# Batch 0 loaded and normalised by itself, its queries evicted by two engines, its values in a bank of their own

**Profile.** How to read it: one execution, slowest core, us unless ns; L and a number is a source line. 1 busy time by engine, 2 the same in 40 slices (tenths; PEclk the granted TensorE clock), 3 DMA queues, 4 the chain that set the end, 5 groups by cost and what they waited for, 6 DMA issues and landing times.

```text
span 248.9 us, 5616 instructions
## 1 busy us (share of the span) xinstructions
PE 232.9 (94%) x2117; PEld 191.0 (77%) x2117; DVE 189.4 (76%) x474; ACT 125.4 (50%) x297; POOL 142.6 (57%) x213
## 2 busy tenths in 40 slices
PE   7597999999999999999799999999999999999991
PEld 2464777686867675779699978888887889999990
DVE  3486979798789855799779528999999976767654
ACT  2367576858586776545553677433683422111100
POOL 3857476868494959865877891222436663444301
PEclk9999999999999999999989999999999999999997
DMA  6996000000000017430000000000000000000011
GB/s 165 390 350 185 4 3 3 3 3 0 3 3 0 4 38 303 144 111 3 1 0 3 0 4 0 1 0 0 3 1 0 0 3 0 21 24 21 24 40 44
DMA packets 9210, 11.84 MB, mean 48 GB/s; under 512 B 864, under 2 KB 8032, under 8 KB 9184
## 3 DMA queue, kind: packets, MB, share of 16 engines
q1 hardware_dynamic: 8896, 11.21, 13.5%
q10 hardware_dynamic: 288, 0.27, 0.6%
HBM read 10.43 MB, written 1.05 MB: 46 GB/s over the span
## 4 chain that ended last, share of the span: by engine, by line
PE 67%; DVE 11%; POOL 9%; ACT 5%; issue 5%; DMA 1%; POOLq 0%; ACTq 0%; DVEq 0%
PE ps L1226 10%; PE ps L1228 10%; PE ps L1227 10%; PE ps L1366 7%; PE ps L1236 6%; PE ps L1440 5%; PE ps L1329 3%; PE ps L1350 3%; POOL pT L448 2%; PE ps L1313 2%; ACT xnT L606 2%; PE ps L1463 2%; PE ps L1510 1%; PE ps L1572 1%; ACT qT_hi L641 1%
## 5 line engine op out<-in xcount | busy, mean ns | idle before, releaser
L448 POOL TENSOR_SCALAR_AFFINE_SELECT pT<-pT 128x512 f32<-128x512 f32 x32 | 23.7, 765 | 24.9 <-ACT pT L650 24.9
L1366 PE MATMUL ps<-kv,toep 128*128 128x288 f32 x96 | 30.0, 422 | 0.2 <-ACT Y L663 0.2
L573 POOL TENSOR_TENSOR hT_lo<-gs,hT_hi 128x512 fp32r<-128x512 f32 x9 | 12.2, 1355 | 30.3 <-ACT hT_hi L803 30.3
L921 DVE TENSOR_REDUCE negmax<-ps 128x4 bf16<-128x512 f32 x32 | 19.9, 683 | 1.8 <-PE ps L1285 1.8
L663 ACT COPY Y<-ps 128x320 f32<-128x320 f32 x32 | 14.4, 448 | 13.3 <-PE ps L1366 13.2
L650 ACT ACTIVATE pT<-ps 128x512 f32<-128x512 f32 x32 | 17.3, 601 | 4.6 <-PE ps L1313 4.6
L1366 PEld LDWEIGHTS ps<-kv,toep 128*128 128x128 f32 x96 | 16.2, 189 | 4.3 <-issue 1.8
L798 ACT ACTIVATE gs<-ps 128x512 f32<-128x512 f32 x16 | 9.6, 600 | 19.6 <-PE ps L1228 19.6
L568 POOL TENSOR_TENSOR rstd<-var,power 128x1 f32<-128x1 f32 x8 | 4.4, 549 | 25.4 <-DVE var L1180 25.4
L853 ACT CAST cT_hi<-ps 128x512 fp32r<-128x512 f32 x8 | 4.7, 586 | 27.8 <-PE ps L1572 27.8
L1226 PE MATMUL ps<-down_hi,hT_lo 128*128 128x256 f32 x64 | 18.2, 284 | 0.0
(11 more groups left out here) (218 smaller groups left out, 738.7 us busy)
## 6 DMA issues: line engine op xcount, KB each, us to landing
toep<-in_L_xattn_ssm_kernel SPq DMA_DIRECT2D x4, 512.0 KB, 9.4
kk<-in_ctx SPq DMA_DIRECT2D x1, 1152.0 KB, 9.7
gate_sb<-in_L_ffn_gate_w SPq DMA_DIRECT2D x1, 1024.0 KB, 5.1
up_sb<-in_L_ffn_up_w SPq DMA_DIRECT2D x1, 1024.0 KB, 8.4
down_sb<-in_L_ffn_down_w SPq DMA_DIRECT2D x1, 1024.0 KB, 5.6
out<-y_out SPq DMA_DIRECT2D x8, 128.0 KB, 1.7
x_sb<-in_x SPq DMA_DIRECT2D x1, 768.0 KB, 11.1
deT<-in_L_ffn_down_embed SPq DMA_DIRECT2D x1, 512.0 KB, 7.1
```

What stands on the lines that cost most here:

```text
L448: nc.gpsimd.affine_select(out=pT[:, r, :, :, :].rearrange("p t e q -> p (t e) q"), in_=pT[:, r, :, :, :].rearrange("p t e q -> p (t e) q") ...
L573: nc.gpsimd.tensor_tensor(hT_lo[:, m, 512 * g:512 * (g + 1)], gs[:, u % 3, :], hT_hi[:, m, 512 * g:512 * (g + 1)], ALU.subtract).then_inc( ...
L921: V.tensor_reduce(negmax[:, r, 0:KC * 2], sc_ps[:, r, :].rearrange("p (h k) -> p h k", k=P), AX.X, ALU.max, negate=True).then_inc(s["max_r ...
L1366: last = M(conv_ps.rearrange("p (b n) -> p b n", n=NPR)[:, :, 0:NU], toep[:, h, d * P:(d + 1) * P], kv[:, h // 2 % 2, k, h % 2, :, :, :].r ...
```

**Timings so far.**

- time, median of 3: 249.14 us (249.12 to 250.46)
- profiled execution, its own time: 250.62 us
- profiled execution, span: 248.9 us
- TensorE busy: 232.9 us (94%)
- VectorE busy: 189.4 us (76%)
- ScalarE busy: 125.4 us (50%)
- GpSimd busy: 142.6 us (57%)
- chain that ended last: TensorE 67%, VectorE 11%, GpSimd 9%, ScalarE 5%

**Reference program.**

```python
mu = jnp.mean(X, axis=-1, keepdims=True)
var = jnp.mean(jnp.square(X - mu), axis=-1, keepdims=True)
Xn = (X - mu) * jax.lax.rsqrt(var + EPS) * ln_g + ln_b
Q = split_heads(Xn @ Wq + bq)
K = split_heads(Xn @ Wk + bk)
V = split_heads(Xn @ Wv + bv)
scores = jnp.einsum('bhqd,bhkd->bhqk', Q, K) / jnp.sqrt(jnp.float32(D_HEAD))
scores = jnp.where(causal, scores, jnp.float32(-jnp.inf))
A = jax.nn.softmax(scores, axis=-1)
```

**Patch.** The first transfer brings batch 0 alone; batch 1 comes in a transfer of its own behind the three weights. The statistics, the power and the normalisation of batch 0 are done by themselves, those of batch 1 later. TensorE runs 12 matmuls on ones instead of 15. The two chunks of batch 0's queries go to two PSUM banks, 5 and 6; VectorE evicts the chunk in bank 5 and ScalarE that in bank 6, with a bias that VectorE has multiplied by the head selection. The values of batch 0 go to bank 7 and no longer wait for the queries' eviction; the first convolutions, which use bank 7, wait for the values' eviction.

```diff
-    WARM = 15
+    WARM = 12
...
-            sp.dma_start(x_sb[:, 0:2, :], xr[:, 0:2, :]).then_inc(s["loaded_x0"], 16)
+            sp.dma_start(x_sb[:, 0:1, :], xr[:, 0:1, :]).then_inc(s["loaded_x0"], 16)
             for n, w in (("k", wk), ("q", wq), ("v", wv)):
                 sp.dma_start(w_sb[n][:, :, :], chunks(w)).then_inc(s[f"loaded_w{n}"], 16)
+            sp.dma_start(x_sb[:, 1:2, :], xr[:, 1:2, :]).then_inc(s["loaded_x01"], 16)
...
             pool.wait_ge(s["var1_ready"], 1)
-            nc.gpsimd.tensor_tensor(rstd1[:, 0:2], var1[:, 0:2], power[:, 0:2], ALU.pow).then_inc(s["rstd1_ready"], 1)
+            nc.gpsimd.tensor_tensor(rstd1[:, 0:1], var1[:, 0:1], power[:, 0:1], ALU.pow).then_inc(s["rstd1_ready"], 1)
...
             nc.gpsimd.tensor_copy(ident_bf[:, :], ident[:, :]).then_inc(s["consts_ready"], 1)
+            pool.wait_ge(s["var1_ready"], 2)
+            nc.gpsimd.tensor_tensor(rstd1[:, 1:2], var1[:, 1:2], power[:, 1:2], ALU.pow).then_inc(s["rstd1_ready"], 1)
             nc.gpsimd.memset(vext[:, :, :, DH + 1:VW], 0.0).then_inc(s["ones_column_ready"], 1)
...
             rounded_keys(0)
+            act.wait_ge(s["Q_in_psum"], 1)
+            act.wait_ge(s["query_bias_ready"], 1)
+            for e in range(2):
+                nc.scalar.activation(qT[:, 0, 1, e, :], ps[:, 6, 0:P], ACT.Identity, bias=q_bias[:, e:e + 1],
+                                     scale=head_sel[:, e:e + 1]).then_inc(s["qT_ready"], 1)
             rounded_queries(0)
...
-                V.tensor_tensor(vext[:, b % 2, :, 0:DH], V_ps.rearrange("p (h e) -> p h e", h=H),
+                src = V_ps if b else ps[:, 7, 0:D]
+                V.tensor_tensor(vext[:, b % 2, :, 0:DH], src.rearrange("p (h e) -> p h e", h=H),
...
-            variances(0, 2)
+            variances(0, 1)
             dve.wait_ge(s["identity_ready"], 1)
             for e in range(2):
-                link(V.tensor_reduce(head_sel[:, e:e + 1],
+                note(V.tensor_reduce(head_sel[:, e:e + 1],
                                      ident[:, :].rearrange("p (g e i) -> p g e i", g=RG, e=2)[:, :, e, :],
                                      AX.XY, ALU.add))
+            dve.wait_ge(s["rstd1_ready"], 1)
+            xhat(0)
+            dve.wait_ge(s["vector_done"], n[0])
             link(V.tensor_scalar(head_sel[:, :], head_sel[:, :], float(DH) ** -0.5, None, ALU.mult))
+            dve.wait_ge(s["loaded_cols"], 16)
+            V.tensor_scalar(q_bias[:, :], head_sel[:, :], bq_col[:, 1:2], None, ALU.mult).then_inc(s["query_bias_ready"], 1)
+            dve.wait_ge(s["loaded_x01"], 16)
+            variances(1, 2)
             link(V.tensor_reduce(sel_col[:, :],
                                  ident[:, :].rearrange("p (r j) -> p j r", r=RG)[:, 0:KC * 2, :], AX.X, ALU.add))
             V.tensor_copy(sel_row[:, :, :], bc(sel_col[:, :], 2, P)).then_inc(s["selector_ready"], 1)
-            dve.wait_ge(s["rstd1_ready"], 1)
-            xhat(0)
+            dve.wait_ge(s["rstd1_ready"], 2)
             xhat(1)
-            dve.wait_ge(s["loaded_cols"], 16)
-            q_cols(0)
+            dve.wait_ge(s["Q_in_psum"], 1)
+            for e in range(2):
+                V.tensor_scalar(qT[:, 0, 0, e, :], Q_ps[:, 0, :], bq_col[:, 0:1], head_sel[:, e:e + 1], ALU.add, ALU.mult
+                                ).then_inc(s["qT_ready"], 1)
...
             def project_values(b):
                 if b == 0:
                     pe.wait_ge(s["loaded_wv"], 16)
-                pe.wait_ge(s["qT_ready"], 2 * KC * (b + 1))
+                else:
+                    pe.wait_ge(s["qT_ready"], 2 * KC * (b + 1))
                 if b < FIRST_SPLIT:
                     for k in range(KC):
-                        last = M(V_ps, xnT[:, b % 2, k, :], w_sb["v"][:, k, :], start=(k == 0), stop=(k == KC - 1))
+                        last = M(V_ps if b else ps[:, 7, 0:D], xnT[:, b % 2, k, :], w_sb["v"][:, k, :], start=(k == 0), stop=(k == KC - 1))
...
                 if h < 2:
                     pe.wait_ge(s["kv0_ready"], KC)
+                    pe.wait_ge(s["values_ready"], 1)
...
             project_keys(0)
-            project_queries(0)
+            pe.wait_ge(s["loaded_wq"], 16)
+            for c, q_ps in ((0, Q_ps[:, 0, :]), (1, ps[:, 6, 0:P])):
+                for k in range(KC):
+                    last = M(q_ps, w_sb["q"][:, k, c * P:(c + 1) * P], xnT[:, 0, k, :], start=(k == 0),
+                             stop=(k == KC - 1))
+            last.then_inc(s["Q_in_psum"], 1)
             project_values(0)
```

More of the change, by code:

```diff
@@ L144, in decoder_layer @@
         rsum = sb("rsum", [P, H])
+        q_bias = sb("q_bias", [P, 2])
         stat2 = sb("stat2", [P, 6])
@@ L239, in decoder_layer @@
         names = []
-        names += ("loaded_x0 loaded_x1 loaded_cols loaded_rows loaded_toep0 loaded_toep1 loaded_toep2 loaded_toep3 "
+        names += ("loaded_x0 loaded_x01 loaded_x1 loaded_cols loaded_rows loaded_toep0 loaded_toep1 loaded_toep2 loaded_toep3 "
                   "loaded_ctx0 loaded_ctx1 loaded_wq loaded_wk loaded_wv loaded_wo loaded_wqr loaded_key "
@@ L247, in decoder_layer @@
         names += "gpsimd_done vector_done".split()
-        names += "identity_ready mask_ready consts_ready ones_column_ready".split()
+        names += "identity_ready mask_ready consts_ready ones_column_ready query_bias_ready".split()
         names += ("moments1_ready var1_ready rstd1_ready xhat_ready xT_in_psum xnT_ready xnT_hi_ready xnT_lo_ready "
@@ L453, in norm_rstd @@
             def norm_rstd(i):
-                pool.wait_ge(s["var1_ready"], i + 1)
+                pool.wait_ge(s["var1_ready"], i + 2)
                 nc.gpsimd.tensor_tensor(rstd1[:, 2 * i:2 * i + 2], var1[:, 2 * i:2 * i + 2],
@@ L1001, in _ @@
                     if b + 2 < B:
-                        dve.wait_ge(s["rstd1_ready"], (b + 2) // 2 + 1)
+                        dve.wait_ge(s["rstd1_ready"], (b + 2) // 2 + 2)
                         xhat(b + 2)
@@ L1006, in _ @@
                 if b == 0:
-                    dve.wait_ge(s["rstd1_ready"], 2)
+                    dve.wait_ge(s["rstd1_ready"], 3)
                     xhat(2)
@@ L1246, in project_queries @@
             def project_queries(b):
[L1247 to L1250, removed]
+                pe.wait_ge(s["values_ready"], b)
                 project_cols(b, "q", Q_ps).then_inc(s["Q_in_psum"], 1)
```

**Outcome.** Run time went up by 1.5%.

The changed kernel took 252.59 us (median of 4, 252.32 to 254.82) against 249.13 us: ratio 1.0147, 95% interval 1.0091 to 1.0204. It is slower by 3.5 us, where 248.3 us with at most 249.4 was predicted.

The account below looks back on a forecast made before the run. The prediction took the first 20 us to be one chain of short steps from engine to engine; 0.8 us net gained there, kept by later stages, off 249.14 gave 248.3 us, range 247.3 to 249.4.

Parts of the forecast that it names:

- the 0.8 us that were counted as gained: First 20 us, up to the first convolution and keys of batch 1: net gain of 0.8 us, kept by later stages.
- Batch 0 is normalised 1.2 to 1.5 us earlier.: Head: half the transfer, one batch of statistics, no selector work ahead of the normalisation; 1.2 to 1.5 us earlier.
- The second transfer, that of batch 1, holds the query columns, to about 11.3 us.: VectorE's two query columns: transfer lands about 8.6 us, queries end near 11.3 us instead of 11.80, gaining 0.5 us.
- Scores 1 us earlier.: Scores of batch 0: earlier queries and values off the path, less query rounding on ScalarE, bring them about 1 us earlier.
- GpSimd's second power moves its products to near 11 us, the first convolution and the keys of batch 1 come at about 14.2 us, and 0.8 us are gained there.: GpSimd: 2.46 us of products start near 11 instead of 9.60; convolution, then keys, about 14.2 us; 0.8 us gained.
- Taking the values off the path was counted as a gain of up to 1.1 us and nothing else.: Value products ahead of the scores: up to 1.1 us gained, less about 0.6 for rounding the queries on ScalarE.
- Later stages keep what is gained or lost here.: Stages behind the first 20 us: chained to this one, they should keep its 0.8 us gain.
- The strongest way to the other side was a late second transfer, 249.5 us.: Second transfer a microsecond or more late, query columns and GpSimd's products slip equally: 249.5 us; no separate chance given.

**Why the prediction was wrong.**

**The cause.** The change makes GpSimd compute the power of batch 1 ahead of its memsets and of the first products for the convolution. These then start at 11.06 us instead of 9.60, and GpSimd runs instructions that read SBUF one behind another until 16.9 us. In that time VectorE computes the four weights of the first convolution, each from two tiles in SBUF, and these took 3.98 us instead of 1.30; the values, the row maxima of the scores (16.03 us instead of 13.78) and the first convolution (16.21 instead of 13.93) stand behind them. With one of the two operands read from PSUM the same instructions took 336 ns (median) instead of 1,079 each, and the kernel 249.84 us instead of 252.59. The other way round, the kernel before with GpSimd's products held back to 11.29 us, and nothing else changed, had weights of 4.28 us; among executions at full clock (a mean granted clock of TensorE of 0.993 or more) it took 250.81 us against 249.19, so 1.6 us more. The Trainium skill has this rule in "SBUF — State Buffer", section "Who interferes with whom": a VectorE instruction with two inputs in SBUF contends with a GpSimd instruction that reads SBUF, and one with at most one SBUF input, outside the 2-port performance modes, does not. The trace agrees, at 1,079 and 336 ns; no run here separates GpSimd's reads from its writes.

**The second part of it.** TensorE was left idle for 2.2 us between the values and the scores of batch 0 and for 2.0 us ahead of the first convolution, and its clock stood at 1.2 GHz from 13.1 to 19.9 us: the first convolution and the projections of batch 1 took 4.28 us instead of 2.50. With matmuls on ones, whose result nobody uses, in both stretches to keep TensorE busy, and the weights still slow, the kernel took 250.56 us, 2.0 less. About 0.6 of that may come from the transfer of batch 1, which landed earlier in that kernel's profiled execution (8.37 us instead of 8.95). The Trainium skill, "TensorE: Matmul & The Clock Gate", section "What's actually happening", has the clock set by how busy TensorE has been. The trace agrees in the direction: 0.63 and 0.51 of the full clock from 12 to 16 and from 16 to 20 us, with the two idle stretches, against 1.00 in the kernel before.

**The sum.** With the weights' operand in PSUM and matmuls on ones in the first stretch, and so without either loss, the kernel took 248.78 us in its executions at full clock, 0.4 less than the 249.19 of the kernel before; by the medians of all (248.89 and 249.33) the difference is as large, with an interval that includes none. The slow weights add 1.7 us (250.49 with both stretches filled). The rest to the 252.59 of the changed kernel, 2.1 us, is the clock and the later transfer together; how they share it stays open, as the changed kernel was not measured again on the chip of the other runs. So of the 0.8 us that were counted as gained at most about half shows, and 3.8 us of losses were not counted.

Point by point:

- *Batch 0 is normalised 1.2 to 1.5 us earlier.* It was 1.8 us: the normalisation starts at 4.58 us instead of 6.40 in the timelines (6.48 is its place in the chain). But TensorE still had its twelve matmuls on ones to run, which took 5.30 us from 1.06 on, and the first transpose came at 6.16 instead of 6.94. This was not where it was lost, since VectorE's query columns waited for the transfer of batch 1 and not for it.
- *The second transfer, that of batch 1, holds the query columns, to about 11.3 us.* Right in kind: the chain goes through that transfer, the statistics, the power and the normalisation of batch 1. In the profiled execution the columns were done at 11.87 us, no earlier than before (11.79); in the profile with both stretches filled, at 11.29.
- *Scores 1 us earlier.* They started at 12.63 instead of 12.96 us, 0.3 earlier.
- *GpSimd's second power moves its products to near 11 us, the first convolution and the keys of batch 1 come at about 14.2 us, and 0.8 us are gained there.* This is the step that failed. The start was right, 11.06 us. But the cost of the move was taken to be the readiness of the products alone, and its effect on VectorE's weights was put at nothing: they had run in 1.30 us while GpSimd had a pause from 12.06 to 12.82 us, the move takes that pause away, and they took 3.98 us. The convolution came at 16.21 us and the keys at 17.51 instead of 14.99. A small part of this is the change's other new wait, that of the first convolution for the values' eviction out of bank 7: it started 0.43 us behind the weights, and 0.14 us behind them in the kernel before with products held back.
- *Taking the values off the path was counted as a gain of up to 1.1 us and nothing else.* TensorE's clock was put at nothing. The move leaves TensorE without work while the queries wait, and the low clock that followed, with the later transfer, is the 2.1 us above.
- *Later stages keep what is gained or lost here.* Right: the first masking of probabilities on GpSimd started 3.28 us late, at 23.39 us, and the end came 3.46 us late.
- *The strongest way to the other side was a late second transfer, 249.5 us.* The transfer landed at 8.95 us, 0.35 later than reckoned; the time went elsewhere, and the danger that came true was not among those named.

**What to carry to other kernels.**

When an edit moves a GpSimd instruction, look at what VectorE does in its new place, not only at who waits for its result: an instruction of VectorE with two SBUF operands beside a string of GpSimd's took three times its time here, and an operand in PSUM avoided that. A duration read from a trace holds for the neighbours it had. Work taken off the critical path of TensorE leaves a hole, and the clock can fall with it: two holes of 2 us, with a clock at half speed for 6.8 us, went with a loss of about 2 us here. Either fill them or count that. And compare executions at the same clock: mixed, the held-back products seemed to cost 2.2 us instead of 1.6.

**What the runs showed of the hardware.**

- In the changed kernel VectorE's instructions with two SBUF operands got through about one for each instruction of GpSimd, the last three ending some 0.15 us behind one of GpSimd's, while GpSimd's products slowed only from 2.46 to 2.54 us. Why GpSimd goes first no run here shows.
- The same instructions with one operand in PSUM took 335 to 339 ns beside the same work of GpSimd.
- The matmuls on ones at the start doubled their pace at different times in different executions: fifteen took 4.83 us in the profile before, twelve took 5.30 us in that after. Fewer of them did not mean an earlier end. The granted clock in the profile reads 1.00 through both.
- Idle stretches of about the same length took the clock down in one execution and not in another of nearly the same kernel: after 2.27 us idle between values and scores it stayed at full speed in the profile with the weights' operand in PSUM, and after 2.34 us there it fell in that with matmuls on ones ahead of the first convolution only.
